# A language-model tower on one core: the projection passes of a tile spread over five slots, with three PSUM banks for tiles and three for transposes

## What was changed

The four passes of the first projection's middle and last third go to two slots that each hold four attends, and the slot with the single attend gets none; the eight passes of the second projection are split over two slots. The stages behind them move: `N_AT` by two slots, `OUT_AT` by three. A tile now holds its `tl` bank for up to 14 slots, so there are three `tl` banks (index `t % NTL`) and three ring banks in place of two and four. The scores at the start, which used four ring banks, use the third `tl` bank as their fourth.

```diff
-    H_AT = {OL_AT + 1: range(0, 4), OL_AT + 2: range(4, 12)}
-    N_AT = OL_AT + 3
+    H_AT = {OL_AT + 1: range(0, 4), OL_AT + 3: range(4, 8), OL_AT + 4: range(8, 12)}
+    N_AT = OL_AT + 5
     ST_AT = N_AT + 1
     XN_AT = ST_AT + 1
     XT_AT = XN_AT + 1
     XL_AT = XT_AT + 1
-    Y_AT = {XL_AT + 2: range(0, 8)}
+    Y_AT = {XL_AT + 2: range(0, 4), XL_AT + 3: range(4, 8)}
     B_AT = ST_AT
-    OUT_AT = XL_AT + 3
+    OUT_AT = XL_AT + 4
...
-    NROW, NRING, NWT = 3, 4, 4
+    NROW, NRING, NWT, NTL = 3, 3, 4, 3
...
-        tl = [pb("tl0"), pb("tl1")]
+        tl = [pb(f"tl{i}") for i in range(NTL)]
+
+        score_banks = ring + [tl[2]]
...
-            def turn(src, s):
+            def turn(src, t):
                 for c in range(KC):
-                    mm = nc.tensor.transpose(tl[s][:, c * P:c * P + P], src[:, s, c * P:c * P + P], ident[:])
+                    mm = nc.tensor.transpose(tl[t % NTL][:, c * P:c * P + P], src[:, t % 2, c * P:c * P + P], ident[:])
                 return mm
...
-                        mm = nc.tensor.matmul(tl[s][:], a[:, s, c, :], b[:, c, :], start=(i == 0), stop=(i == len(passes) - 1))
+                        mm = nc.tensor.matmul(tl[t % NTL][:], a[:, s, c, :], b[:, c, :], start=(i == 0), stop=(i == len(passes) - 1))
...
-                    wait(pe, s_out, t - 1)
-                    if t < 2:
+                    wait(pe, s_out, t + 1 - NTL)
+                    if t < NTL:
                         pe.wait_ge(s_ln, 2 * TPB)
-                    turn(o32, t % 2).then_inc(s_ot, 1)
+                    turn(o32, t).then_inc(s_ot, 1)
```

More of the change, by code:

```diff
@@ L358, in keep_scores @@
                     nc.scalar.copy(by_id[:, :, HQ * g + a, :],
-                                   ring[a][0:TH, 0:2 * T].rearrange("p (c t) -> p c t", c=2)).then_inc(s_s_act, 1)
+                                   score_banks[a][0:TH, 0:2 * T].rearrange("p (c t) -> p c t", c=2)).then_inc(s_s_act, 1)
             def sum_wf(c):
@@ L408, in _ @@
                     wait(act, s_h, t - 1)
-                    nc.scalar.copy(o_hi[:, t % 2], tl[t % 2][:].rearrange("p (c i) -> p c i", c=KC)).then_inc(s_ohi, 1)
+                    nc.scalar.copy(o_hi[:, t % 2], tl[t % NTL][:].rearrange("p (c i) -> p c i", c=KC)).then_inc(s_ohi, 1)
                 if (t := tile_at(n, XT_AT)) is not None:
@@ L412, in _ @@
                     wait(act, s_y, t - 1)
-                    nc.scalar.copy(x_hi[:, t % 2], tl[t % 2][:].rearrange("p (c i) -> p c i", c=KC)).then_inc(s_xhi, 1)
+                    nc.scalar.copy(x_hi[:, t % 2], tl[t % NTL][:].rearrange("p (c i) -> p c i", c=KC)).then_inc(s_xhi, 1)
         @block.vector
@@ L471, in keep_scores @@
                     nc.vector.tensor_copy(by_id[:, :, HQ * g + a, :],
-                                          ring[a][0:TH, 0:2 * T].rearrange("p (c t) -> p c t", c=2)).then_inc(s_s_dve, 1)
+                                          score_banks[a][0:TH, 0:2 * T].rearrange("p (c t) -> p c t", c=2)).then_inc(s_s_dve, 1)
             fixed = {"ops": 0}
@@ L611, in _ @@
                     wait(dve, s_h, t - 1)
-                    nc.vector.tensor_tensor(o_lo[:, t % 2], tl[t % 2][:].rearrange("p (c i) -> p c i", c=KC), o_hi[:, t % 2],
+                    nc.vector.tensor_tensor(o_lo[:, t % 2], tl[t % NTL][:].rearrange("p (c i) -> p c i", c=KC), o_hi[:, t % 2],
                                             ALU.subtract).then_inc(s_olo, 1)
@@ L621, in _ @@
                     wait(dve, s_h2b, t - 1)
-                    nc.vector.scalar_tensor_tensor(out=h2[:, s, :], in0=tl[s][:], scalar=down[:, 0:1],
+                    nc.vector.scalar_tensor_tensor(out=h2[:, s, :], in0=tl[t % NTL][:], scalar=down[:, 0:1],
                                                    in1=prow[:, s, :], op0=ALU.mult, op1=ALU.add).then_inc(s_h2, 1)
@@ L645, in _ @@
                     wait(dve, s_y, t - 1)
-                    nc.vector.tensor_tensor(x_lo[:, t % 2], tl[t % 2][:].rearrange("p (c i) -> p c i", c=KC), x_hi[:, t % 2],
+                    nc.vector.tensor_tensor(x_lo[:, t % 2], tl[t % NTL][:].rearrange("p (c i) -> p c i", c=KC), x_hi[:, t % 2],
                                             ALU.subtract).then_inc(s_xlo, 1)
@@ L653, in _ @@
                     wait(dve, s_store[s], 16 * (t // 2))
-                    nc.vector.scalar_tensor_tensor(out=y[:, s, :], in0=tl[s][:], scalar=thr[:, 3:4],
+                    nc.vector.scalar_tensor_tensor(out=y[:, s, :], in0=tl[t % NTL][:], scalar=thr[:, 3:4],
                                                    in1=h2b[:, s, :], op0=ALU.mult, op1=ALU.add).then_inc(s_out, 1)
@@ L717, in score_quad @@
                         r = slice(HD * a, HD * a + HD)
-                        mm = nc.tensor.matmul(ring[a][0:TH, c * T:c * T + T], q_t[r, g, c * TH:c * TH + TH], k_t[r, g, :],
+                        mm = nc.tensor.matmul(score_banks[a][0:TH, c * T:c * T + T], q_t[r, g, c * TH:c * TH + TH], k_t[r, g, :],
                                               start=True, stop=True, skip_group_check=True)
@@ L838, in _ @@
                     pe.wait_ge(s_o, 2 * t + 2)
-                    wait(pe, s_out, t - 1)
-                    if t < 2:
+                    wait(pe, s_out, t + 1 - NTL)
+                    if t < NTL:
                         pe.wait_ge(s_ln, 2 * TPB)
-                    turn(o32, t % 2).then_inc(s_ot, 1)
+                    turn(o32, t).then_inc(s_ot, 1)
                 if (t := tile_at(n, XT_AT)) is not None:
                     pe.wait_ge(s_xn, t + 1)
-                    turn(xn, t % 2).then_inc(s_xt, 1)
+                    turn(xn, t).then_inc(s_xt, 1)
 def kernel(x, L0_tok_catid_time_matrix, L0_attn_Wq, L0_attn_Wk, L0_attn_Wv, L0_attn_Wp, L0_ffn_weight, L0_ffn_bias):
```

## The computation

```python
h = softmax(table, axis=1)[x]                       # 4 x 1024 x 512
a = layernorm(h)
q, k, v = (a @ W.T split into 16 heads of 32 for W in (Wq, Wk, Wv))
attn = softmax(where(causal, q @ k.T / sqrt(32), -inf))
h = h + (attn @ v) @ Wp.T
w_t = clip(round(wf / (mean(abs(wf)) + 1e-10)), -1, 1) * mean(abs(wf))
h = h + layernorm(h) @ w_t.T + bias
```

## Where the time went without the edit

| What | Value |
|---|---|
| median of 3 runs | 463.1 us |
| the profiled execution, its own time | 459.18 us |
| its span in the trace | 457.4 us |
| TensorE matmul (PE) busy | 425.7 us, 93% |
| TensorE weight load (PEld) busy | 361.4 us, 79% |
| VectorE (DVE) busy | 370.7 us, 81% |
| ScalarE (ACT) busy | 321.1 us, 70% |
| GpSimd (POOL) busy | 135.5 us, 30% |
| attends (L791), 1408 records | 201.9 us |
| projection passes (L816), 640 records | 185.4 us, 383 ns each |
| block transposes (L768), 672 records | 109.0 us |

### Profiler output for the unedited kernel

The page is one execution under the profiler, slowest core; times in us unless marked ns, Lnnn a source line. Parts: engine busy times, 40 slices in busy tenths (PEclk is TensorE's granted clock), DMA queues, the critical chain, the costliest instruction groups (busy, mean ns, idle before and its releaser), DMA issues.

```text
span 457.4 us, 10068 instructions
## 1 busy us (share of the span) xinstructions
PE 425.7 (93%) x3223; PEld 361.4 (79%) x3223; DVE 370.7 (81%) x1525; ACT 321.1 (70%) x820; POOL 135.5 (30%) x157
## 2 busy tenths in 40 slices
PE   2981999889999999999999999999999999999984
PEld 1871989768888888888888888888888888888851
DVE  5661486798999999999988888888888888888753
ACT  5482177558877777787877777777777777777720
POOL 3051120232233333333333333333333333332211
PEclk9996575979999999999999999999999999999999
DMA  7787341345444444444444444444444454441101
GB/s 268 286 285 233 122 135 69 115 145 166 165 158 160 153 160 160 160 153 162 155 162 166 164 165 160 166 167 168 168 168 167 168 168 168 168 168 48 45 25 46
DMA packets 16285, 71.28 MB, mean 156 GB/s; under 512 B 1842, under 2 KB 1874, under 8 KB 12226
## 3 DMA queue, kind: packets, MB, share of 16 engines
q0 software_dynamic: 7520, 52.43, 33.5%
q1 hardware_dynamic: 8714, 18.21, 11.4%
HBM read 58.29 MB, written 12.35 MB: 154 GB/s over the span
## 4 chain that ended last, share of the span: by engine, by line
issue 55%; POOL 25%; PE 14%; DVE 2%; ACT 2%; DMA 1%; POOLq 0%; SPq 0%; DVEq 0%
POOL wq L321 9%; POOL wq L286 6%; POOL rows L281 6%; POOL rstd L325 4%; PE av L694 3%; PE av L791 3%; PE tl L816 2%; PE av L750 2%; PE ring L768 2%; DMA tbl<-table 1%; ACT rows L394 1%; PE tl L670 1%; PE ring L718 0%; PE tl L750 0%; PE tl L672 0%
## 5 line engine op out<-in xcount | busy, mean ns | idle before, releaser
L791 PEld LDWEIGHTS av<-v_blk,WT 128*128 128x128 f32 x1408 | 205.0, 198 | 17.1 <-ACT WT L387 1.3
L394 ACT ACTIVATE rows<-rows,nb 128x168 f32<-128x168 f32 x512 | 188.3, 432 | 20.6 <-DVE nb L577 20.3
L791 PE MATMUL av<-v_blk,WT 128*128 128x66 f32 (+1 forms) x1408 | 201.9, 265 | 0.5 <-ACT WT L387 0.4
L816 PE MATMUL tl<-packed,parts 128*128 128x512 f16 x640 | 185.4, 383 | 3.9 <-DVE parts L612 2.5
L577 DVE CUSTOM_DVE_ANT_0 rows<-rows,lcount,neg_one 128x168 f32<-128x168 f32 x512 | 174.2, 387 | 10.2 <-DMA rows<-quad_rows,ids_col 10.2
L387 ACT COPY WT<-ring 128x512 f32<-128x512 f32 x192 | 102.5, 534 | 81.0 <-PE ring L768 78.4
L768 PE MATMUL ring<-ident,rows 128*128 128x128 f32 x672 | 109.0, 281 | 0.6 <-ACT rows L394 0.6
L768 PEld LDWEIGHTS ring<-ident,rows 128*128 128x128 f32 x672 | 85.7, 149 | 14.9 <-ACT rows L394 1.0
L816 PEld LDWEIGHTS tl<-packed,parts 128*128 128x128 f16 x640 | 73.1, 126 | 30.6 <-DVE parts L612 2.8
L321 POOL TENSOR_TENSOR wq<-wv,bias_b 128x512 f32<-128x512 f32 x32 | 43.0, 1344 | 155.8 <-DVE wv L622 146.3
L281 POOL DMA_INDIRECT rows<-score_rows,ids_col x30 | 30.5, 1017 | 105.5 <-PE ring L768 105.0
(11 more groups left out here) (109 smaller groups left out, 238.6 us busy)
## 6 DMA issues: line engine op xcount, KB each, us to landing
out<-wv SPq DMA_DIRECT2D x32, 256.0 KB, 2.0
quad_rows<-by_id SPq DMA_DIRECT2D x4, 441.0 KB
score_rows<-by_id SPq DMA_DIRECT2D x1, 1764.0 KB
wk<-wk_t SPq DMA_DIRECT2D x1, 1024.0 KB, 6.8
wq<-wq_t SPq DMA_DIRECT2D x1, 1024.0 KB, 9.1
wv<-wv_t SPq DMA_DIRECT2D x1, 1024.0 KB, 11.3
wp<-wp_t SPq DMA_DIRECT2D x1, 1024.0 KB, 13.4
wf<-wf_t SPq DMA_DIRECT2D x1, 1024.0 KB, 14.9
```

What stands on the lines that cost most here:

```text
L394: ex = nc.scalar.activation(w, w, ACT.Exp, bias=nb[:, n % 4, a:a + 1], scale=-1.0)
L791: mm = nc.tensor.matmul(av[b][:, at:at + V1 * (1 + two)], WT[:, m % NWT, step, :], v_blk[:, k // UB, k % UB, :, :].rearrange("p s d -> p ( ...
L816: mm = nc.tensor.matmul(tl[s][:], a[:, s, c, :], b[:, c, :], start=(i == 0), stop=(i == len(passes) - 1))
```

## Expected

The prediction took TensorE to bound the kernel: cheaper slots save 0.5 us a tile, about 14 us over 28 to 30 tiles, against 2 to 3 us for a longer tail, giving 452 us, range 446 to 460 us.

## Measured

New time over old: 1.066, so slower.

The change makes the kernel slower: 493.26 us median (491.45 to 495.58, 4 runs) beside 462.98 us before (now the median of 4), a ratio of 1.066 with a 95% interval of 1.0609 to 1.0711. The profiled execution's span is 489.7 us, 32.3 us more than before; between the medians it is 30.3 us.

A forecast was written before the change was run, and what follows sets the result against it.

The forecast's parts named there:

- four passes alternating with four attends: TensorE's slots in a tile: 20 passes cost 3.88 us before, five slots of four 3.35 to 3.4, saving 0.5 us.
- The smaller ring: Fewer ring banks should cost nothing, since a unit's eviction already has to precede its attends one slot later.
- The longer tail: Eight more passes of the second to last tile move behind the last attend, adding 2 to 3 us.
- VectorE's 10.3 us: VectorE's work in a tile, claimed to fit still when the tile shortens from 11.7 to 11.2 us.
- The slower case that was named: ScalarE and VectorE late between transposed layer norm and next attends: TensorE waits 0.6 us a tile, 468 us; slower 0.10.

## Looking back

### Why the prediction was wrong

**The main cause.** The change moved three VectorE stages (the statistics, the normalized row, the final sum) in between two fixed points of VectorE's program. At the first, the low part of a tile's transposed output (what ScalarE's fp16 cast leaves over), VectorE waits for TensorE's transpose and the cast. At the second, the write-out of the following tile's first nine heads, TensorE waits for VectorE: the tile after that can't begin its attends earlier. VectorE takes 5.38 us from the one to the other instead of 4.20, while TensorE's time over the same stretch fell from 6.09 to about 5.1 us; so TensorE lost 1.2 us in each tile, and a tile took 12.47 us instead of 11.70. With the write-out two slots earlier alone, the kernel went from 493.3 to 472.3 us; with the final sum three slots later alone, to 470.7; with both, to 459.9, 0.4% below the kernel before (462.0 beside it, a ratio of 0.9961).

**What was right.** TensorE was the bound before, and four passes alternating with four attends are cheaper than the old grouping: a slot of four attends and four passes took 1.95 us as forecast, and without the 1.2 us of waiting a tile would take 12.47 - 1.2 = 11.3 us, against a forecast of 11.2. No run reached that; the shortest steady tile, with both stages moved, took 11.52 us. The smaller ring costs nothing: the banks alone gave 461.2 us, a ratio of 1.0012 (0.9968 to 1.0057). The longer tail was overrated at 2 to 3 us: from the last attend to the end it is 20.1 us before (437.34 to 457.4) and 20.7 after (469.05 to 489.7).

**The step that failed.** "With a tile at 11.2 instead of 11.7 us, VectorE's 10.3 us still fits, though small waits may come back." That compares VectorE's work over a whole tile with the length of a tile. It was the wrong test, even where the sum fits. VectorE works in program order and is tied to TensorE at two places in each tile, once where it waits for a cast and once where TensorE waits for it. Time before the first place can't be carried past it: there VectorE stood idle for 0.51 us while the next stretch was 1.2 us too long. The place of each stage between two such ties had to be counted, not the sum over a tile. The sum was off too: the changed order put GpSimd's bias addition beside a min-reduction, which cost VectorE 1.0 us more in each tile. VectorE was then busy for 11.3 us of a tile (90.37 of 100 us, at 12.47 us a tile), more than the 11.2 that were forecast for the whole tile. That was not what made the kernel slower: with the addition left out it took 494.1 us, no less. But with both stages moved VectorE is busy for 96.78 of 100 us and a tile takes 11.52.

**The slower case that was named.** The prediction's way to a slower kernel had ScalarE and VectorE too late between the transposed layer norm and the next attends, 0.6 us in a tile, 468 us, at a chance of 0.10. The kind of wait was right, the place and size were not: the one that came was on the write-out, twice as long. One near the named place, 0.3 us for an eviction behind the cast of the transposed layer norm, appeared only with the write-out two slots earlier.

**The rest of the 30 us.** The 31 intervals between successive bias additions on GpSimd sum to 389.4 us after and 359.1 before, a difference of 30.3, and 31 times 0.77 us gives 24. The rest comes from the first twelve intervals (161.1 against 142.0 us, 9.9 more than 0.77 each; the last two, in the tail, are 2.1 us shorter than before). From the third on every second one there holds two more VectorE instructions that finish a piece of the count table (L483 and L486, 1.3 us at 174.92 to 176.23) between the same two ties, and the tile then took 13.78 us, or 15.44 and 16.90 us where TensorE's granted clock also fell. Before the change the same instructions gave tiles of 12.5 and 10.9 us in turn, 11.7 in the mean, and TensorE did not wait: there was slack to hold them. What the clock cost by itself was not tested.

### What to carry to other kernels

An engine that is busy 88% of the time, as VectorE was before the change, does not have 12% to spare at any place. Where two in-order engines wait for each other at fixed places in a loop, add up the work between each pair of such places, for both engines, before moving a stage: slack in one stretch is lost to the next. And when a cheaper order on the busy engine brings nothing, look at which instruction of another engine it now waits for, and at what stands in front of that one.

### What the runs showed of the hardware

A min-reduction on VectorE that reads two tensors from SBUF took 1.40 us instead of 0.38 when GpSimd's addition of two SBUF tensors (1.34 us) had begun 0.14 us before it. In the kernel before, the addition ran beside VectorE's statistics of a tile, which read one tensor; these took 0.69 us there (312.70, beside the addition at 312.56) and 0.68 after the change, away from the addition:

```profile
312.70 0.69 DVE L628 BATCH_NORM_STATS2 st<-wv 128x6 f32<-128x512 f32 x1
```

The Trainium skill's page "SBUF — State Buffer", section "SBUF: two separate sides", says that VectorE and GpSimd share one pair of ports as an exclusive lock, which a VectorE instruction needs if it has two SBUF inputs, and that the later of the two stands still. The traces agree in both cases, as far as GpSimd's times, which are rough, can say: the reduction ended 0.20 us behind the addition (303.38 against 303.18). With the addition left out, no min-reduction took more than 395 ns.

Between 105 and 200 us TensorE's granted clock fell twice in the changed kernel, to a mean of 0.86 from 146 to 158 us and of 0.79 from 172 to 188; before the change it was 1.00 from 105 to 200 us. The windows view after shows the second fall and the stretch behind it:

```profile
177.00:186.00 9.00, 7.78 (x38) 6.75 (x38) 5.26 (x27) 3.94 (x10) 0.59 (x1) 0.62 0.64 212
186.00:200.00 14.00, 13.00 (x109) 11.81 (x107) 12.79 (x48) 10.43 (x27) 4.71 (x5) 1.00 0.40 133
```

A mean of 0.62 in nine microseconds says that most of them ran at 1.2 GHz instead of 2.4. Ahead of each fall TensorE waited 1.0 us for the normalized row and 1.2 us for the write-out. But the same two waits stand in three other early tiles (at 206.19 and 208.50 us, for one), and there the clock stayed at 1.00. So these waits alone do not account for the falls, and what does is open.
